# A long LSTM: fewer fillers, a scan for the cell, a rewritten tail, and one 512-column bias matmul on 128 rows

### Which function is being tuned?

```python
x = x + _L2_ffn_ref(_layernorm(x, axis=-1), ...)

def _L2_ffn_ref(x, W_ih, W_hh, b_ih, b_hh, W_lin, b_lin, fw_att, bw_att):
    x_proj = jnp.einsum('btd,gd->btg', x, W_ih) + b_ih + b_hh
    def step(carry, xp):
        h, c = carry
        gates = xp + h @ W_hh.T
        i, f, g, o = jnp.split(gates, 4, axis=-1)
        c = jax.nn.sigmoid(f) * c + jax.nn.sigmoid(i) * jnp.tanh(g)
        h = jax.nn.sigmoid(o) * jnp.tanh(c)
        return ((h, c), h)
    ...                                   # 512 steps, lstm_out is every h
    logits = jnp.einsum('bth,lh->btl', lstm_out, W_lin) + b_lin
    g = jnp.argmax(logits, axis=-1)[..., None]
    w = g * lstm_out
    inc = jnp.cumsum(w, axis=1)
    prefix = inc - w
    suffix = inc[:, -1:, :] - inc
    return 2.0 * lstm_out + prefix * fw_att + suffix * bw_att
```

### What was edited?

FILLERS goes from 5 to 4, and three fillers stand behind a piece and one behind a bias. The bias of a gate is one matmul of 512 columns in place of four of 128, so five steps of each eight carry a bias or a piece and three carry fillers alone; its operands `b_sum` and `ones` have 128 rows in place of one, of which rows 1 to 127 of `b_sum` are zero. The start loses its 16 fillers. The cell becomes a product f*c, which needs only the sigmoids, and a scan over (0, g) and (f*c, i) pairs of 32 columns, that leaves the new c in every second column. The tail computes the logits' difference in one matmul, and the head as three terms that TensorE sums in PSUM while it turns them; its sums for the next sequence go ahead of the addition of the current one.

```diff
@@ -30,7 +30,7 @@
...
-FILLERS = 5
+FILLERS = 4
...
@@ -1458,15 +1458,16 @@
         with Stage(nc) as inner:
             sb2 = lambda n, s: inner.enter_context(nc.sbuf_tensor("l_" + n, s, F32))
             sem = lambda n: inner.sem("l_" + n)
-            ones = sb2("ones", [1, PIECE * B])
-            b_sum = sb2("b_sum", [1, 4 * D])
+            ones = sb2("ones", [P, N])
+            b_sum = sb2("b_sum", [P, 4 * D])
             zeros = sb2("zeros", [P, P])
-            sig_if, gc = sb2("sig_if", [P, 2, B]), sb2("gc", [P, 2, B])
-            prods, sig_o, tanh_c = sb2("prods", [P, 2, B]), sb2("sig_o", [P, B]), sb2("tanh_c", [P, B])
-            started = sem("started")
+            pairs, zero_g, cells = sb2("pairs", [P, 2, B, 2]), sb2("zero_g", [P, B, 2]), sb2("cells", [P, B, 2])
+            sig_o, tanh_c = sb2("sig_o", [P, B]), sb2("tanh_c", [P, B])
+            sig_if, fc_part, c_now = pairs[:, :, :, 0], pairs[:, 0, :, 1], cells[:, :, 1]
+            started, b_zeroed = sem("started"), sem("b_zeroed")
             i_f_ready, g_ready, o_ready = sem("i_f_ready"), sem("g_ready"), sem("o_ready")
-            if_g_done, tanh_c_done = sem("if_g_done"), sem("tanh_c_done")
-            prods_done, c_done, h_done = sem("prods_done"), sem("c_done"), sem("h_done")
+            if_done, g_done, tanh_c_done = sem("if_done"), sem("g_done"), sem("tanh_c_done")
+            fc_done, c_done, h_done = sem("fc_done"), sem("c_done"), sem("h_done")
 
             def chunks(eng, step):
 
...
@@ -1483,24 +1484,22 @@
             with nc.Block() as block:
                 @block.tensor
                 def _(pe):
-                    def piece(t, n, par):
-
-
-                        gate, k, kind = n // 8, n % 8 // 2, n % 2
-                        o = G[:, par, gate, k * P:(k + 1) * P]
+                    def bias(gate, par):
+
+                        pe.matmul(G[:, par, gate, :], b_sum[:, gate * D:(gate + 1) * D], ones[:, :],
+                                  start=True, stop=False, skip_group_check=True)
+
+                    def piece(t, gate, k, par):
+
                         cols = slice(gate * D, (gate + 1) * D)
-                        if kind == 0:
-                            pe.matmul(o, b_sum[0:1, cols], ones[0:1, :], start=(k == 0), stop=False,
-                                      skip_group_check=True)
-                        else:
-                            pe.matmul(o, res["W_ihT"][:, cols], seq[:, bass.ds(t + k * PIECE + 1, PIECE), :],
-                                      start=False, stop=False, skip_group_check=True)
-
-                    def fill(n, s, par):
-
-
-                        for _ in range(n):
-                            pe.matmul(G[:, par, s // 8, s % 8 // 2 * P:(s % 8 // 2 + 1) * P],
+                        pe.matmul(G[:, par, gate, k * P:(k + 1) * P], res["W_ihT"][:, cols],
+                                  seq[:, bass.ds(t + k * PIECE + 1, PIECE), :],
+                                  start=False, stop=False, skip_group_check=True)
+
+                    def fill(n, gate, par):
+
+                        for i in range(n):
+                            pe.matmul(G[:, par, gate, i % 4 * P:(i % 4 + 1) * P],
                                       zeros[:, :], res["W_ihT"][:, 0:P], start=False, stop=False,
                                       skip_group_check=True)
 
@@ -1513,14 +1512,22 @@
                                             start=False, stop=True, skip_group_check=True)
                             if ready is not None:
                                 ins.then_inc(ready, 1)
-                        if more:
-                            piece(t - s + CHUNK, s, 1 - par)
-                        fill(FILLERS, s, 1 - par)
-
-                    pe.wait_ge(started, 4)
-                    for n in range(32):
-                        piece(0, n, 0)
-                    fill(16, 31, 0)
+                        gate, k = s // 8, s % 8 - 1
+                        if more and k < 0:
+                            bias(gate, 1 - par)
+                            fill(1, gate, 1 - par)
+                        elif more and k < CHUNK // PIECE:
+                            piece(t - s + CHUNK, gate, k, 1 - par)
+                            fill(FILLERS - 1, gate, 1 - par)
+                        else:
+                            fill(FILLERS, gate, 1 - par)
+
+                    pe.wait_ge(started, 5)
+                    for gate in range(4):
+                        bias(gate, 0)
+                    for k in range(CHUNK // PIECE):
+                        for gate in range(4):
+                            piece(0, gate, k, 0)
                     chunks(pe, step)
 
                 @block.scalar
@@ -1528,32 +1535,37 @@
                     def step(t, s, par, more):
                         cols = slice(s * B, (s + 1) * B)
                         a.wait_ge(i_f_ready, t + 1)
-                        a.activation(sig_if[:, :, :], G[:, par, 0:2, cols], ACT.Sigmoid)
+                        a.activation(sig_if, G[:, par, 0:2, cols], ACT.Sigmoid).then_inc(if_done, 1)
                         a.wait_ge(g_ready, t + 1)
-                        a.activation(gc[:, 0, :], G[:, par, 2, cols], ACT.Tanh).then_inc(if_g_done, 1)
+                        a.activation(zero_g[:, :, 1], G[:, par, 2, cols], ACT.Tanh).then_inc(g_done, 1)
                         a.wait_ge(o_ready, t + 1)
                         a.activation(sig_o[:, :], G[:, par, 3, cols], ACT.Sigmoid)
                         a.wait_ge(c_done, t + 2)
-                        a.activation(tanh_c[:, :], gc[:, 1, :], ACT.Tanh).then_inc(tanh_c_done, 1)
+                        a.activation(tanh_c[:, :], c_now, ACT.Tanh).then_inc(tanh_c_done, 1)
                     chunks(a, step)
 
                 @block.vector
                 def _(v):
                     v.memset(seq[:, 0, :], 0.0).then_inc(h_done, 1)
-                    v.memset(gc[:, 1, :], 0.0).then_inc(c_done, 1)
+                    v.memset(cells[:, :, :], 0.0).then_inc(c_done, 1)
+                    v.memset(zero_g[:, :, :], 0.0).then_inc(started, 1)
                     v.memset(ones[:, :], 1.0).then_inc(started, 1)
+                    v.memset(b_sum[:, :], 0.0).then_inc(b_zeroed, 1)
+                    v.wait_ge(b_zeroed, 1)
                     v.memset(zeros[:, :], 0.0).then_inc(started, 1)
-                    v.tensor_tensor(b_sum[:, :], res["b_ih"][:, :], res["b_hh"][:, :], ALU.add)\
+                    v.tensor_tensor(b_sum[0:1, :], res["b_ih"][:, :], res["b_hh"][:, :], ALU.add)\
                         .then_inc(started, 2)
 
                     def step(t, s, par, more):
                         v.wait_ge(c_done, t + 1)
-                        v.wait_ge(if_g_done, t + 1)
-                        v.tensor_tensor(prods[:, :, :], sig_if[:, :, :], gc[:, :, :], ALU.mult)\
-                            .then_inc(prods_done, 1)
-                        v.wait_ge(prods_done, t + 1)
-                        v.tensor_tensor(gc[:, 1, :], prods[:, 0, :], prods[:, 1, :], ALU.add)\
-                            .then_inc(c_done, 1)
+                        v.wait_ge(if_done, t + 1)
+                        v.tensor_tensor(fc_part, pairs[:, 1, :, 0], c_now, ALU.mult).then_inc(fc_done, 1)
+                        v.wait_ge(fc_done, t + 1)
+                        v.wait_ge(g_done, t + 1)
+                        v.tensor_tensor_scan(cells[:, :, :].rearrange("p b k -> p (b k)"),
+                                             zero_g[:, :, :].rearrange("p b k -> p (b k)"),
+                                             pairs[:, 0, :, :].rearrange("p b k -> p (b k)"),
+                                             0.0, ALU.mult, ALU.add).then_inc(c_done, 1)
                         v.wait_ge(tanh_c_done, t + 1)
                         v.tensor_tensor(seq[:, t + 1, :], sig_o[:, :], tanh_c[:, :], ALU.mult)\
                             .then_inc(h_done, 1)
@@ -1563,37 +1575,45 @@
         with Stage(nc) as inner:
             sb2 = lambda n, s: inner.enter_context(nc.sbuf_tensor("l_" + n, s, F32))
             c2 = lambda n, **k: Count(inner, nc, "l_" + n, **k)
-            wrep, ones = sb2("wrep", [P, 2, P]), sb2("ones_n", [P, N])
-            hc, h2 = res["front_zF"], [z[:, :, :].rearrange("p t d -> p (t d)") for z in res["front_z"]]
-            l0 = [sb2(f"l0{i}", [P, N]) for i in range(2)]
-            g, w, inc, pre = (sb2(n, [P, N]) for n in ("g", "w", "inc", "pre"))
-            suf = g
-            oF = [sb2(f"oF{i}", [P, N]) for i in range(2)]
-            rep = c2("rep", per=1)
-            hc_ready, logits_ready, l0_ready = c2("hc_ready"), c2("logits_ready"), c2("l0_ready")
-            ch = Chain(inner, nc, "l_sums", 5)
-            oF_ready, oF_turned, x_done = c2("oF_ready", credit=1), c2("oF_turned"), c2("x_done", credit=1)
-            LG = [[bank(0), bank(1)], [bank(2), bank(3)]]
-            OT = [bank(4), bank(5)]
```

(99 more changed lines are left out.)

### What does the profiler show before the change?

The page is one execution under the profiler, slowest core; times in us unless marked ns, Lnnn a source line. Parts: engine busy times, 40 slices in busy tenths (PEclk is TensorE's granted clock), DMA queues, the critical chain, the costliest instruction groups (busy, mean ns, idle before and its releaser), DMA issues. The chain is left out here.

```text
span 5384.2 us, 90940 instructions
## 1 busy us (share of the span) xinstructions
PE 4986.1 (93%) x31410; PEld 4089.0 (76%) x31410; DVE 2442.8 (45%) x8512; ACT 2009.0 (37%) x5306; POOL 288.9 (5%) x429
## 2 busy tenths in 40 slices
PE   8899988888999899999999986999988889999999
PEld 5688855666777689999999973777745547888888
DVE  3355567776555611222222236444444435555555
ACT  1244444443333322233333333555544453333332
POOL 1000000110000100000000000000021110000000
PEclk9999999998999888999999997999988889999999
DMA  4000000000000000000000000000000000000000
GB/s 135 1 0 0 0 0 0 0 0 1 0 0 0 0 1 2 2 2 1 2 2 2 1 1 0 0 0 0 0 1 0 0 1 3 6 4 4 6 4 7
DMA packets 31720, 25.73 MB, mean 5 GB/s; under 512 B 4250, under 2 KB 28882, under 8 KB 30932
## 3 DMA queue, kind: packets, MB, share of 16 engines
q1 hardware_dynamic: 30052, 20.94, 1.3%
q10 hardware_dynamic: 1392, 1.38, 0.1%
HBM read 18.12 MB, written 4.19 MB: 4 GB/s over the span
## 5 line engine op out<-in xcount | busy, mean ns | idle before, releaser
L706 PEld LDWEIGHTS psum<-r_L_W,m_hF 128*128 128x128 f32 (+1 forms) x6144 | 764.8, 192 | 111.1 <-issue 47.1
L706 PE MATMUL psum<-r_L_W,m_hF 128*128 128x128 f32 (+1 forms) x6144 | 776.0, 276 | 12.3 <-ACT m_hF L767 12.3
L1503 PE MATMUL psum<-r_W_ihT,l_zeros 128*128 128x128 f32 x5152 | 712.6, 287 | 0.0
L1503 PEld LDWEIGHTS psum<-r_W_ihT,l_zeros 128*128 128x128 f32 x5152 | 640.8, 198 | 29.8 <-issue 1.6
L1510 PE MATMUL psum<-l_seq,r_W_hhT 128*128 (+1 forms) x4096 | 519.8, 259 | 10.7 <-issue 10.7
L1510 PEld LDWEIGHTS psum<-l_seq,r_W_hhT 128*128 128x128 f32 x4096 | 514.7, 197 | 12.1 <-issue 11.8
L1552 DVE TENSOR_TENSOR l_prods<-l_sig_if,l_gc 128x32 f32<-128x32 f32 x512 | 98.6, 193 | 813.5 <-ACT l_gc L1533 813.5
L193 PE MATMUL psum<-m_z_high,m_W_high 128*128 128x512 f32 (+1 forms) x1024 | 438.2, 428 | 28.0 <-DVE m_W_low L833 15.1
L762 ACT ACTIVATE m_gate<-psum 128x512 f32<-128x512 f32 (+1 forms) x384 | 229.3, 597 | 619.0 <-PE psum L193 617.5
L864 DVE SCALAR_TENSOR_TENSOR m_acc<-psum,m_c,m_acc 128x128 f32<-128x128 f32 x1344 | 378.5, 345 | 178.8 <-PE psum L706 172.0
L811 DVE TENSOR_TENSOR m_hF<-psum,m_gate 128x512 f32<-128x512 f32 (+1 forms) x384 | 262.5, 689 | 391.7 <-ACT m_gate L762 388.5
(11 more groups left out here) (272 smaller groups left out, 7745.4 us busy)
## 6 DMA issues: line engine op xcount, KB each, us to landing
r_X<-in_x SPq DMA_DIRECT2D x16, 256.0 KB, 4.4
out_x<-r_X SPq DMA_DIRECT2D x16, 256.0 KB, 2.2
r_L_W<-in_L_w1T SPq DMA_DIRECT2D x1, 1364.0 KB
r_L_W<-in_L_w3T SPq DMA_DIRECT2D x1, 1364.0 KB
r_adj_t<-in_adj_t ACTq DMA_DIRECT2D x1, 1024.0 KB, 6.0
r_L_W<-in_L_w2T SPq DMA_DIRECT2D x8, 128.0 KB
r_WihT<-in_WihT SPq DMA_DIRECT2D x1, 1024.0 KB
r_WhhT<-in_WhhT SPq DMA_DIRECT2D x1, 1024.0 KB
```

The lines of the kernel that those rows point to most:

```text
L706: ins = pe.matmul(Y[e % 2][:, t * P:(t + 1) * P], hF[e % 2 * C + j][0:size, t * P:(t + 1) * P], w["W2"][0:size, e, j, :], start=(j == 0), ...
L1503: pe.matmul(G[:, par, s // 8, s % 8 // 2 * P:(s % 8 // 2 + 1) * P], zeros[:, :], res["W_ihT"][:, 0:P], start=False, stop=False, skip_group ...
```

### What were the times without the change?

| what | value |
|---|---|
| three runs | 5387.41 us median, 5364.51 to 5390.33 |
| profiled execution, time and span | 5386.0 us, 5384.2 us |
| TensorE busy, weight loads | 4986.1 us (93%), 4089.0 us |
| VectorE, ScalarE, GpSimd busy | 2442.8, 2009.0, 288.9 us |
| mean granted clock of the whole run | 0.95 |
| recurrence, first to last cell product (L1552) | 1922.4 to 3194.5 us of the span |
| tail, first to last result of VectorE (L1642, 16 sequences) | 3205.0 to 3310.4 us of the span |

### What did the forecast say?

The prediction took the recurrence's dependency chain, 2.11 us a step and 2.16 with some clock lost, as the bound. Its terms -159 - 8 - 2 - 20 = -189 us gave 5198 us, between 5150 and 5265.

### Faster or slower?

The edit cost 8.3% of the run time.

The changed kernel took 5824.46 us against 5388.87 us (medians of four runs each), a ratio of 1.0833 with a 95% interval of 1.0795 to 1.0871. It is slower by 8%, where 5198 us and "faster" had been forecast. The profiled execution has a span of 5811.4 us, 427 us more than before.

The account below looks back on a forecast made before the run.

Parts of the forecast that it names:

- with some clock lost because TensorE now idles a tenth of each step, I take 2.16 us: In the recurrence: a small clock loss raises the step from 2.11 to 2.16 us, against 2.47 us before.
- the recurrence 159 to 167 us shorter: In the recurrence: 512 steps save 159 us, and about 8 us more since early steps were slower.
- The half-clock case: In the recurrence: TensorE's idle tenth brings half clock for most of it, 3.65 us a step, near 5990 us; chance 0.04.
- The chain: In the recurrence: the dependency chain of an ordinary step takes over as limit, 2.28 - 0.17 = 2.11 us.
- the scan of 32 columns: In the recurrence's cell: one scan takes some 0.22 us where product and addition took 0.39 us.
- Start and tail: Start some 2 us shorter; tail at 6 us against 7 us, with a few more less, say 20 us less.

### Why was the prediction wrong?

**The main cause.** The change takes matmuls with a zero operand out of the recurrence: from ten filler records a step to eight, to six beside a piece and to two beside a bias. They add nothing to the result, but they kept TensorE's granted clock at 2.4 GHz. With them gone the clock fell to 1.2 GHz about 50 us into the recurrence and stayed there for the other 1700 us. A step then took 3.41 us, bound by TensorE's own 16 records of 0.213 us, in place of about 2.49 us on average before, and the recurrence grew by 482 us. Two runs show it from both sides. FILLERS at 4 in the old kernel, with nothing else changed, did the same: 6143.4 us (one run) against 5367.5. And FILLERS at 6 in the changed kernel, which gives most steps 20 records as before, brought the clock back to 0.96 on average over the recurrence, and the kernel to 5247.2 us.

**The step that failed** is the term "with some clock lost because TensorE now idles a tenth of each step, I take 2.16 us". It priced the clock as a small tax that grows with the idle share, 0.05 us on top of 2.11, and so forecast the recurrence 159 to 167 us shorter. What was measured is 3.41 us a step and 482 us more. In place of a tax the runs show a switch between two levels, 1.00 and 0.50, that doesn't always go back. The half-clock case had been named, at 5990 us and a chance of 0.04; it was the true one. Its price was 166 us too high, since it doubled 0.114 us to 0.228 a record where 0.213 was measured, and left out the 57 us that start and tail gave.

**Holding the clock and getting it back are two things.** With four fillers the clock fell in steady steps, with no pause ahead. With five fillers, the rest of the change kept (18 records in most steps, where the old kernel had 20), it held for a whole round of the loop (64 steps), 134 us at 2.10 us a step, then fell at TensorE's pauses of 3.0 and 2.3 us at the turn of the hardware loop, and didn't return: 5927.2 us. With five fillers and the loop written out there was no pause, the clock was full for 1000 us on end, and the kernel took 5087.6 us, 5.4% less than the old one. With six fillers and the loop it fell at turns and was full again within about 50 us: 5247.2 us, 2.5% less. The old kernel does the same at its turns, and its trace showed it: half clock from 2080 to 2110 us behind a pause of 1.9 us, a short spell more, and full from 2118 us on. A mean of 0.98 over 300 us hid that.

**Busy isn't enough.** The Trainium skill, "TensorE: Matmul & The Clock Gate", Part 1, says of the clock that "the default state is throttled, and activity releases the throttle", and its table names the full-clock state busy. That the clock fell when matmuls were taken out fits the first sentence. The table, read with the profile's busy time, does not fit here: TensorE was recorded as busy for 396 of 400 us, and in the run with five fillers for 204 of 204 us, at a granted clock of 0.50 throughout. The measurement decides: a busy row of this profile doesn't tell whether the clock comes back. Busy time is stretched by the half clock itself: eight recurrent records took 1.73 us there and 1.06 at full clock. Nor did it warn of the fall: in the old kernel with FILLERS at 4, TensorE was recorded as busy for 4.00 of 4.00 us at full clock ten microseconds before the clock fell.

**The chain was forecast well.** At full clock a step of the changed kernel took 2.09 to 2.10 us, against 2.11 in the forecast; the scan of 32 columns took 0.225 us against 0.22. The saving by the cell is real and shows as soon as the clock is there: the old kernel with FILLERS at 4 took 2.29 us a step as long as its clock was full. The cell isn't what lost the clock either: with the old cell put back the changed kernel took 5843.9 us in one run, and the clock fell sooner, some 5 us after the first cell product in place of 48 us after the first scan. With the loop written out, so that the waits compare with constants, a step took 2.01 us; that term was in no forecast. Faster steps come closer together, and the runs fit that this helps to hold the clock; it was not tested by itself.

**The bias on 128 rows** was not told apart in the forecast. Put back on one row, still with 512 columns, the kernel took 5867.6 us in one run, 43 us more; a bias step was 4.25 us in place of 3.84 us at half clock, an estimated 25 us over the 60 such steps. The padding was never the trouble.

**Start and tail were under-priced.** The start had been given 2 us and gave 23: the old one ran its 32 small matmuls and 16 fillers at a clock of 0.50 (1892 to 1919 us), while the new one ran its 16 pieces at full clock, 32 records in 3.73 us. Why the clock rose there earlier is not shown. The tail had been given 20 us and gave 34: a sequence took 4.8 us, near the 5 us forecast for full clock, and not the 6 us of a mixed one. There the clock rose to full within some 8 us of the last step, with TensorE busy for only 80 of 102 us (3638 to 3740 us, clock 0.88, the last half-clock steps included). Together these 57 us are small beside the 482. Both are read from the traces; neither part was put back alone.

**What stays open** is which property of the steps decides whether the clock holds or returns. The number of records in a step isn't enough. With 18 a step the old kernel with FILLERS at 4 lost the clock after 20 us, at 2.29 us a step; the changed kernel with five fillers held it for 134 us at 2.09 us, and the last 32 steps of the old kernel held it at 2.08 us. How closely the steps follow each other is the obvious candidate, but these kernels differ in their bias matmuls too, and columns, weight loads and pace were not varied one at a time. Four fillers with the loop written out, and the old kernel without its loop, weren't tried.
